# Routing pieces at other steps, and the sum of gathered rows spread over more steps

**Trace summary.** How to read it: one execution, slowest core, us unless ns; L and a number is a source line. 1 busy time by engine, 2 the same in 40 slices (tenths; PEclk the granted TensorE clock), 3 DMA queues, 4 the chain that set the end, 5 groups by cost and what they waited for, 6 DMA issues and landing times.

```text
span 1163.2 us, 21134 instructions
## 1 busy us (share of the span) xinstructions
PE 1058.2 (91%) x6888; PEld 806.2 (69%) x6888; DVE 842.2 (72%) x2832; ACT 622.2 (53%) x1080; POOL 515.6 (44%) x520
## 2 busy tenths in 40 slices
PE   4999998959999988699999968998989999998998
PEld 2566665635566656588888858997976666766776
DVE  4987776777998966575665434878785988989743
ACT  2656664436566545245443424554536666765775
POOL 0000000000677477247727777777745777771000
PEclk9999999969999999799998988999989999999999
DMA  9999200000111034245544746775655554564332
GB/s 272 315 287 321 110 1 1 1 0 1 44 51 50 30 88 115 88 156 177 188 134 136 223 163 203 219 223 182 195 190 174 169 206 149 166 209 169 116 132 80
DMA packets 105620, 166.77 MB, mean 143 GB/s; under 512 B 13604, under 2 KB 64836, under 8 KB 100870
## 3 DMA queue, kind: packets, MB, share of 16 engines
q1 hardware_dynamic: 89003, 131.84, 34.8%
q0 software_dynamic: 16512, 33.59, 9.8%
HBM read 95.91 MB, written 69.47 MB: 142 GB/s over the span
## 4 chain that ended last, share of the span: by engine, by line
PE 57%; DVE 22%; issue 7%; POOL 6%; DMA 3%; ACT 3%; SPq 0%; POOLq 0%; DVEq 0%; ACTq 0%
PE PS L1961 8%; PE PS L1980 6%; PE PS L735 6%; PE PS L723 5%; POOL sorted_rows L966 5%; PE PS L1953 3%; PE PS L1824 3%; PE PS L1801 3%; PE PS L1970 3%; PE PS L1834 3%; PE PS L1796 3%; PE PS L1817 3%; PE PS L2007 2%; DVE sb_A L560 2%; DVE sb_N L1302 2%
## 5 line engine op out<-in xcount | busy, mean ns | idle before, releaser
L966 POOL DMA_INDIRECT sorted_rows<-sb_XR,sb_POS x256 | 253.8, 991 | 438.8 <-DVE sb_POS L1632 359.6
L985 POOL DMA_INDIRECT sb_Y<-sorted_out,sb_POS x256 | 259.4, 1013 | 98.8 <-issue 66.1
L735 PEld LDWEIGHTS PS<-sb_RT,sb_A 128*128 128x128 f32 x1024 | 131.4, 191 | 76.5 <-issue 41.7
L735 PE MATMUL PS<-sb_RT,sb_A 128*128 128x128 f32 x1024 | 137.1, 277 | 8.2 <-DVE sb_A L560 7.9
L1961 PE MATMUL PS<-sb_WGU,sb_A 128*128 x768 | 136.2, 321 | 0.0
L1671 DVE TENSOR_TENSOR sb_A<-PS,sb_A 128x512 f32<-128x512 f32 x96 | 66.3, 691 | 90.2 <-PE PS L1980 88.6
L1961 PEld LDWEIGHTS PS<-sb_WGU,sb_A 128*128 128x128 f32 x768 | 120.4, 197 | 0.0
L1980 PE MATMUL PS<-sb_RW,sb_A 88*128 x768 | 106.0, 282 | 14.1 <-DVE sb_A L1671 13.8
L560 DVE SCALAR_TENSOR_TENSOR sb_A<-sb_A,sb_RW 128x512 f32<-128x512 f32 x124 | 85.0, 690 | 44.6 <-ACT sb_A L411 41.9
L411 ACT ACTIVATE sb_A<-sb_A 128x512 f32<-128x512 f32 x128 | 91.6, 717 | 45.7 <-DVE sb_A L560 45.6
L723 PE MATMUL PS<-sb_WGU,sb_RT 128*128 128x512 f32 x224 | 115.1, 596 | 0.0
(11 more groups left out here) (320 smaller groups left out, 1919.2 us busy)
## 6 DMA issues: line engine op xcount, KB each, us to landing
sb_RW<-routing SPq DMA_DIRECT2D x31, 1024.0 KB, 7.9
sorted_rows<-sb_RT SPq DMA_DIRECT2D x2, 12288.0 KB, 78.4
sb_A<-sorted_rows SPq DMA_DIRECT2D x96, 256.0 KB
sorted_out<-sb_A SPq DMA_DIRECT2D x96, 256.0 KB
sb_WGU<-in_wgu SPq DMA_DIRECT2D x1, 5664.0 KB, 61.1
sorted_rows<-sb_XR,sb_POS POOLq DMA_INDIRECT x256
sb_Y<-sorted_out,sb_POS POOLq DMA_INDIRECT x256
sb_RW<-in_wd SPq DMA_DIRECT2D x1, 2816.0 KB
```

The source lines that it names most:

```text
L735: ins = mm(PS[:, 4 + g % 2, t * D:(t + 1) * D], SX[k % 4][:, t * P:(t + 1) * P], W2E[:, e, :], start=False, stop=(e == E1 - 1 and t == G - 1))
L966: pool.indirect_dma_start(out=xs[c], in_=XR[:, t, :], in_offset=None, out_offset=bass.IndirectOffsetOnAxis(ap=POS[:, b * TOPK + k:b * TOPK ...
L985: pool.indirect_dma_start(out=GBUF[r][:, k * D:(k + 1) * D], out_offset=None, in_=ys[c], in_offset=bass.IndirectOffsetOnAxis(ap=POS[:, b * ...
```

**Old kernel.**

- median of 3 runs: 1167.57 us (1163.65 to 1169.84)
- profiled execution: 1165.01 us, span 1163.2 us, mean granted clock 0.963
- busy share of the span: PE 91%, DVE 72%, ACT 53%, POOL 44%
- 690 to 710 us, between the expert stages: PE busy 7.64 of 20.00 us, granted clock 0.57
- 710 to 880 us, mostly the second expert stage: PE busy 157.93 of 170.00 us, DVE 133.01, POOL 113.60
- 880 to 1000 us, in the stream: PE busy 113.72 of 120.00 us, DVE 100.47, POOL 93.48
- 1000 to 1163 us, the rest of the stream: PE busy 155.47 of 163.00 us, DVE 111.83, POOL 41.47

**Reference program.**

```python
logits = x @ gate_w.T; scores = jax.nn.sigmoid(logits)
_, topk_idx = jax.lax.top_k(masked, TOP_K)          # 8 of 64, from the 4 best of 8 groups
topk_w = jnp.take_along_axis(scores, topk_idx, axis=1)
topk_w = topk_w / (jnp.sum(topk_w, axis=-1, keepdims=True) + 1e-20) * ROUTED_SCALE
expert_out = jax.vmap(lambda gw_, uw_, dw_: _mlp(x, gw_, uw_, dw_))(Wg, Wu, Wd)
routed = jnp.einsum('eth,te->th', expert_out, rw)
out = routed + shared
```

**Patch.** The pieces of routing move to other steps. In the attention of chunk 1 they take 12 bodies where they took 14, and the two products for the second half (`ranks`, `total`) share one body. In `experts(0)` they start one step earlier and end four steps earlier; three parts of `choose` move ahead of the loop, and the shared expert's steps move around them. In `experts(1)` the rows of 14 tiles are added, one tile in 17/5 = 3.4 steps, where it was 16 tiles, one in 3 steps. The last two tiles are added in steps 3 and 7 of the stream, and the adds of chunk 1 in the stream start at step 12 where they started at step 10. The early pieces of the second layer move by one or two steps with this.

```diff
-        RANKS_A, TOTAL_A, COUNTS_A = 1, 2, 3
-        ROWS_AT, LOGITS_AT, CHOOSE_AT = (8, 9), 10, 12
-        RANKS_AT, TOTAL_AT = 22, 23
-        SHARED_AT = [*range(4, 8), *range(12, 20), *range(24, 44)]
-        T_RANKS, T_TOTAL = 8, 9
+        RANKS_A, TOTAL_A, COUNTS_A = 0, 1, 1
+        ROWS_AT, LOGITS_AT, CHOOSE_AT = (7, 8), 9, 11
+        RANKS_AT, TOTAL_AT = 20, 21
+        SHARED_AT = [*range(11, 19), *range(22, 46)]
+        T_RANKS = 7
...
-        EARLY_W, EARLY_A, EARLY_R, EARLY_Z = 13, (16, 35), 28, (12, 29, 45)
+        TAKEN = 14
+
+        def taken_at(t):
+            return 3 + 17 * t // 5
+
+        EARLY_W, EARLY_A, EARLY_R, EARLY_Z = 13, (18, 37), 30, (14, 30, 45)
...
-                adds_at = [10 + 9 * t // 2 for t in range(TC)]
+                adds_at = [3 + 4 * t for t in range(TC - TAKEN)] + [12 + 9 * t // 2 for t in range(TC)]
...
                 def routing(n):
                     if n == 0:
                         counts_a(c - 1)
+                        positions_of(0)
                     elif n == 1:
-                        positions_of(0)
-                    elif n == 2:
                         rows_of_positions(c - 1, 0, 2 * G)
                         choose(c - 1, 1, (0,))
...
-                    elif n == 11:
+                    elif n == 9:
                         positions_of(1, 2)
                         rows_of_positions(c - 1, 2 * G, TC)
...
                 if not c:
-                    choose(last, 0, (5,))
+                    choose(last, 0, range(5, 9))
...
-                    elif k == TOTAL_AT + 6:
+                    elif k == TOTAL_AT + 4:
                         rows_of_positions(last, 2 * G, TC)
...
                     if c:
-                        n = k - 1
-                        if 0 <= n < 3 * TC and n % 3 == 1:
-                            add_rows(start + n // 3, n // 3 % 4)
-                        if 0 <= n < 3 * TC and n % 3 == 2:
-                            add_to_x(start + n // 3, start)
+                        for t in range(TAKEN):
+                            if k == taken_at(t):
+                                add_rows(start + t, t % 4)
+                            if k == taken_at(t) + 1:
+                                add_to_x(start + t, start)
                         early(k)
```

More of the change, by code:

```diff
@@ L611, in stream @@
                         if j in adds_at:
-                            t = adds_at.index(j)
-                            add_rows(TC + t, t % 4)
+                            b = TAKEN + adds_at.index(j)
+                            add_rows(b, b % 4)
                         if j - 1 in adds_at:
-                            add_to_x(TC + adds_at.index(j - 1), TC)
+                            b = TAKEN + adds_at.index(j - 1)
+                            add_to_x(b, b // TC * TC)
                         if e == 0 and has_a and p:
@@ L934, in expert_pace @@
                 k = 1 + n // 3
+                if k > SS:
+                    return
                 if n % 3 == 0:
@@ L1068, in attention @@
                             ranks_out(c - 1, 1)
-                        if b == lo + T_TOTAL:
-                            total_out(c - 1, 1, 7)
                     g_out(b, 0)
                     g_out(b, 1)
+                    if c and b == lo + T_RANKS:
+                        total_out(c - 1, 1, 7)
                     if b + 2 < hi:
@@ L1340, in routing @@
                         counts_a(c - 1)
+                        positions_of(0)
                     elif n == 1:
-                        positions_of(0)
-                    elif n == 2:
                         rows_of_positions(c - 1, 0, 2 * G)
                         choose(c - 1, 1, (0,))
+                    elif n == 2:
+                        choose(c - 1, 1, (1, 2))
                     elif n == 3:
-                        choose(c - 1, 1, (1, 2))
+                        choose(c - 1, 1, (3, 4))
                     elif n == 4:
-                        choose(c - 1, 1, (3, 4))
+                        choose(c - 1, 1, (5,))
                     elif n == 5:
-                        choose(c - 1, 1, (5,))
+                        choose(c - 1, 1, (6, 7))
                     elif n == 6:
-                        choose(c - 1, 1, (6,))
+                        choose(c - 1, 1, (8,))
+                        chosen_scores(c - 1, 0)
                     elif n == 7:
[L1355 to L1358, removed]
                         counts_b(c - 1, 0)
                         counts_b(c - 1, 1)
-                    elif n == 10:
+                    elif n == 8:
                         positions_of(1, 0)
                         positions_of(1, 1)
-                    elif n == 11:
+                    elif n == 9:
                         positions_of(1, 2)
                         rows_of_positions(c - 1, 2 * G, TC)
-                    elif n == 12:
+                    elif n == 10:
                         table_of_both(c - 1, 0)
                         table_of_both(c - 1, 1)
-                    elif n == 13:
+                    elif n == 11:
                         chosen_scores(c - 1, 1)
@@ L1675, in experts @@
                 if not c:
-                    choose(last, 0, (5,))
+                    choose(last, 0, range(5, 9))
                 def routing(k):
[L1679 to L1683, removed]
+                    if k == 0:
                         dve.wait_ge(m_z, B // G)
                         tile_stats(slice(2 * G, TC), part=0)
-                    elif k == 2:
-                        tile_stats(slice(2 * G, TC), part=1)
                     elif k == COUNTS_A:
@@ L1694, in routing @@
                     elif k == COUNTS_A + 3:
+                        tile_stats(slice(2 * G, TC), part=1)
+                    elif k == COUNTS_A + 4:
                         dve.wait_ge(p_sc[1], 16 * TOPK * (TC // 2) * last)
                         routed_z(last, 2)
-                    elif k == COUNTS_A + 4:
+                    elif k == COUNTS_A + 5:
                         routed_z(last, 3)
@@ L1700, in routing @@
                         choose(last, 1, (k - CHOOSE_AT,))
[L1701 to L1704, removed]
-                    elif k == TOTAL_AT + 6:
+                    elif k == TOTAL_AT + 1:
+                        counts_b(last, 0)
+                        counts_b(last, 1)
+                    elif k == TOTAL_AT + 2:
+                        positions_of(1, 0)
+                        positions_of(1, 1)
+                    elif k == TOTAL_AT + 3:
+                        positions_of(1, 2)
+                    elif k == TOTAL_AT + 4:
                         rows_of_positions(last, 2 * G, TC)
+                    elif k in (TOTAL_AT + 5, TOTAL_AT + 6):
+                        table_of_both(last, k - TOTAL_AT - 5)
                     elif k in (TOTAL_AT + 7, TOTAL_AT + 8):
-                        table_of_both(last, k - TOTAL_AT - 7)
-                    elif k in (TOTAL_AT + 9, TOTAL_AT + 10):
-                        chosen_scores(last, k - TOTAL_AT - 9)
+                        chosen_scores(last, k - TOTAL_AT - 7)
                 if c:
@@ L1871, in attention @@
                         ranks(c - 1, 1)
-                    if c and b == lo + T_TOTAL:
-                        pe.wait_ge(a_y, b)
+                    g(b)
+                    if c and b == lo + T_RANKS:
                         pe.wait_ge(t_rout, 3)
                         total(7, GC)
-                    g(b)
-                    if c and b in (lo + 1, lo + T_RANKS, lo + T_TOTAL):
-                        pe.wait_ge(t_rout, {lo + 1: 2, lo + T_RANKS: 3, lo + T_TOTAL: 4}[b])
+                        pe.wait_ge(t_rout, 4)
+                    if c and b == lo + 1:
+                        pe.wait_ge(t_rout, 2)
                     if b > lo:
@@ L1987, in shared @@
                         if g == 0:
-                            pe.wait_ge(t_rout, NRK + 2)
-                        if g == 1:
                             pe.wait_ge(t_s, 2 * CHUNKS)
-                        if g == 3:
+                        if g == 2:
                             pe.wait_ge(t_rout, NRK + 4)
@@ L2037, in experts @@
                         if k == ROWS_AT[0]:
-                            pe.wait_ge(r_x, 1)
+                            pe.wait_ge(t_rout, NRK + 2)
                         else:
@@ L2044, in experts @@
                     elif k == RANKS_AT:
-                        pe.wait_ge(r_x, 3)
+                        pe.wait_ge(r_x, 2)
                         ranks(CHUNKS - 1, 1)
```

**Outcome.** Faster: a run takes 1.5% less time than it did.

The kernel after took 1151.38 us (median of 4 runs, 1148.63 to 1151.83) against 1167.72 us before (1163.65 to 1169.84). The ratio is 0.9846 with a 95% interval of 0.9819 to 0.9873: it is faster, by 16.3 us between the medians. The profiled execution took 1151.83 us with a span of 1150.0 us, 13.2 us less than before.

The account below looks back on a forecast made before the run. Bound by GpSimd's indirect writes at both expert boundaries, by TensorE and VectorE in lockstep elsewhere. Terms 5.4 + 6.5 + 3 - 1 + 5 - 1 = 18 gave 1149 us, between 1139 and 1160.

Parts of the forecast that it names:

- The second boundary: Before the second expert stage: positions four steps earlier end the writes well ahead; about 5 of 11.78 us remain, 6.5 gained.
- The first boundary: Before the first expert stage: earlier positions close the 11.54 us gap; about 3.3 of 8.74 us remain, 5.4 gained.
- its way to slower: Packed routing holds VectorE past TensorE's slack in attention and first expert steps, crowded stage end stalls it: 1174 us; slower 0.04.
- The second expert stage: TensorE waits 11.7 us for VectorE's output scaling; two tiles of adds fewer and wider spacing give back 3 us.
- crowded last steps: End of the second expert stage: attention steps and statistics crowd the last expert steps, 1 us lost.
- The stream: Last stream: VectorE waits 8.0 us for gathered rows; adds two steps later have about 4.5 us more margin, 5 gained.
- two added tiles: Last stream: the two tiles of adds moved into it cost 1 us.

Follow-up runs that it names:

- a fourth: The kernel after with only the positions of the second chunk's second half held back five steps in the first expert stage: 1162.31 us, ratio 0.9956 to the kernel before.
- The attention's part alone: The kernel before with only the change's routing steps in the attention of chunk 1: 1168.14 us, ratio 1.0003.
- the three parts alone: The kernel before with one part each: attention's routing (1168.14 us), first expert stage's routing (1158.24 us), the adds (1164.85 us).
- the eight traces: Kernel before, the three parts alone, kernel after twice (1151.38, 1150.39 us), first half's positions in their own body (1152.82 us), second half's positions held back (1162.31 us).

**Why the prediction was right.**

**The main cause.** By the traces some 11 of the 16.3 us come from one place: the distance between the starts of the two expert stages. It was 223.55, 224.45 and 224.01 us in three traces with the old routing steps in the first expert stage, and 212.39, 213.42, 212.63 and 213.25 us in four traces with the new ones. With the old steps GpSimd's indirect writes of the second chunk set that distance. Their second half had to wait for VectorE's row positions and began 132.5 us after the stage's start; the writes, most of them 1.27 us apart, ended at 217.5 us, and the loads of the second chunk came behind them. With the new steps the second half begins 111.0 us after the stage's start and the writes end at 193.1 us, so that TensorE's own 206.4 us and about 6 us of stores and loads set the distance. Two runs show this from both sides. With these routing steps alone the kernel took 1158.24 us, 8.4 us less than before by the ratio of the runs (6.1 to 10.9). With the whole change but the second half's positions held back five steps, it took 1162.31 us, 10.9 us more than the change, and TensorE waited 15.51 us at that boundary in place of 5.99.

**The forecast, 1149 us with 1139 to 1160, held: 1151.38 us.** That the middle of it came so near is partly luck: its terms were not all of the right size, and the errors nearly cancel. (The terms sum to 17.9 us, which leads from 1167.57 to 1149.7 us.)

- *The second boundary, 6.5 us gained.* The mechanism was right, but the term measured 11.1 us. The forecast took the one wait of 11.78 us from the profile before. That is what was left of a fixed 224 us in an execution in which TensorE's own stage was long (211.77 us). In two other traces with the same steps TensorE needed 208.5 us, and the wait was 15.45 and 15.94 us. The new steps also shorten TensorE's stage to 206.4 us, for which the forecast had no term.
- *The first boundary, 5.4 us gained.* The wait was sized rightly: it averages 8.18 us in the three traces with the old steps (8.74, 8.71, 7.10) and 2.83 us in the five with the new ones. The step that failed is that it would all be kept. The packed pieces hold VectorE up, and the attention of chunk 1, from its first to its last query transposes, grew from 158.5 to 162.3 us, 3.7 us more. The forecast had named this as its way to slower and given it no term. On average 3.2 us remain, but in one of four traces almost nothing. The distance from that attention's start to the experts was 218.90 to 220.39 us with the old steps; with the new ones it was 215.39 to 216.21 us in three traces and 219.75 us in a fourth. In the fourth, eight matmuls of the dense part ran at a lower granted clock and took 6.75 us in place of 3.70. Moving the first half's positions back to a body of their own gave 1152.82 us: the 2.51 us wait for VectorE became one of 2.92 us in the next body of the attention loop. So VectorE has no room in either.
- *The second expert stage, 3 us gained by fewer and wider-spaced adds, less 1 for crowded last steps.* It failed in its sign: 2.4 us lost on average, and some in every trace with the new steps. TensorE's last three output products waited 2.64, 0.32 and 0.97 us for VectorE before, and 3.03, 2.23 and 1.66 us after, 3.0 us more. The statistics of two groups now share steps 45 and 46, where one had steps 43 and 44 before. This is the crowding for which the forecast took 1 us, and it cost about three times that. The 11.7 us of waits for VectorE stayed (13.4): fewer adds did not help TensorE there.
- *The stream, 5 us gained by later adds less 1 for two added tiles.* Right as a sum: 3.6 us. VectorE's wait for gathered rows fell from 8.0 to 3.5 us.

The last three products of the second expert stage, before and then after, in the timeline of PE:

```profile
867.05 2.07 PE L1980 MATMUL PS<-sb_RW,sb_A 88*128 x8 [2.64 <-DVE sb_A L1671]
868.92 1.06 PE L1970 MATMUL PS<-sb_CON,sb_EX 128*88 128x128 f32 x4
870.30 2.07 PE L1980 MATMUL PS<-sb_RW,sb_A 88*128 x8 [0.32 <-DVE sb_A L1671]
873.35 2.07 PE L1980 MATMUL PS<-sb_RW,sb_A 88*128 x8 [0.97 <-DVE sb_A L1671]
```
```profile
855.61 2.07 PE L1986 MATMUL PS<-sb_RW,sb_A 88*128 x8 [3.03 <-DVE sb_A L1677]
857.47 1.06 PE L1976 MATMUL PS<-sb_CON,sb_EX 128*88 128x128 f32 x4
860.76 2.07 PE L1986 MATMUL PS<-sb_RW,sb_A 88*128 x8 [2.23 <-DVE sb_A L1677]
864.49 2.07 PE L1986 MATMUL PS<-sb_RW,sb_A 88*128 x8 [1.66 <-DVE sb_A L1677]
```

**What stays open.** The attention's part alone measured no gain (1168.14 us, ratio 1.0003, 0.9983 to 1.0022), though its trace reaches the first expert stage some 4 us sooner after the start of that attention. The profiled execution was the fastest of ten, and the others left no trace. So the three parts alone make 11 us, the whole 16 to 18 in two timings, and whether the attention's part pays only beside the others or was read from a lucky execution is not settled. Its trace is one of those in which the dense part ran at the full clock, and no run shows whether the steps have a part in that. Why VectorE's packed pieces cost what they do in the last steps was read from the traces alone; no run tried another order there.

**What to carry to other kernels.**

Where an engine waits at a join for another chain, read the distance between the two joins, and not the wait: the wait is only what that engine's own stage leaves of it, and a slow stage makes it look small (11.78 us here, where two other traces had 15.45 and 15.94). Then ask what bounds the distance once the chain is moved: here GpSimd's chain went from bounding it to 16.89 us of idle time, so by this reading a further shift would give nothing (no run tried it). The first boundary shows the other side: once the wait for GpSimd was gone, a dip of TensorE's clock that the wait had taken up lengthened the program. A piece of work that is packed into fewer steps keeps its length, so look for the room in the engine that runs it, step by step, before a gain at the other end is counted whole.

**What the runs showed of the hardware.**

Most of GpSimd's indirect writes come 1.27 us apart: 0.96 us busy and 0.30 us between two. A few were busy for longer, up to 2.35 us. The Trainium skill says, in "DMA: Bandwidth & Descriptors" under SWDGE vs HWDGE vs iDMA, that the descriptors of GpSimd's transfers, indirect ones too, are computed by software on its cores. The trace agrees in so far as the time stands on GpSimd itself, the last 64 writes of the second chunk taking 82.1 us in the kernel after (589.66 to 671.73 us).

The shorter wait did not spare the slow start of an expert stage. The engines' busy times by stretch, with the granted clock in the column behind POOL, before (8.74 us idle ahead of 478.03 us) and after (2.98 us idle ahead of 478.65 us):

```profile
477.00:480.00 3.00, 1.19 (x5) 0.85 (x6) 0.00 (x0) 0.60 (x1) 0.00 (x0) 0.50 0.85 312
480.00:483.00 3.00, 3.00 (x12) 3.00 (x13) 0.00 (x0) 1.88 (x2) 0.00 (x0) 0.50 0.59 172
483.00:486.00 3.00, 3.00 (x16) 2.91 (x15) 1.98 (x16) 1.06 (x2) 0.00 (x0) 0.61 0.20 59
486.00:489.00 3.00, 2.11 (x17) 1.84 (x14) 2.69 (x13) 2.02 (x4) 0.00 (x0) 1.00 0.41 121
```
```profile
478.00:481.00 3.00, 1.57 (x7) 1.23 (x8) 2.90 (x18) 0.60 (x1) 0.00 (x0) 0.51 0.72 260
481.00:484.00 3.00, 3.00 (x13) 2.94 (x12) 2.83 (x18) 1.88 (x2) 0.00 (x0) 0.50 0.61 165
484.00:487.00 3.00, 3.00 (x25) 2.91 (x24) 1.32 (x6) 1.71 (x4) 0.00 (x0) 0.85 0.26 87
487.00:490.00 3.00, 2.98 (x25) 2.75 (x23) 2.29 (x15) 2.08 (x5) 0.00 (x0) 1.00 0.28 87
```

In both, TensorE begins at the lower level (0.50, which is 1.2 of 2.4 GHz) and is back at the upper one some 6 to 8 us later.

The part of the program ahead of chunk 1's attention, whose steps no kernel here changes, ended between 255.98 and 264.60 us in the eight traces. That spread is half of the change's gain. That part was 4.70 us longer in the profiled execution after than in the one before, so the two spans differ by 13.2 us, while the rest of the program differs by 17.9.
